# A Mamba block with feed-forward: the gate's silu at slot 17 of the chunk's own period

**Trace summary.** The page is one execution under the profiler, slowest core; times in us unless marked ns, Lnnn a source line. Parts: engine busy times, 40 slices in busy tenths (PEclk is TensorE's granted clock), DMA queues, the critical chain, the costliest instruction groups (busy, mean ns, idle before and its releaser), DMA issues.

```text
span 8312.3 us, 122937 instructions
## 1 busy us (share of the span) xinstructions
PE 7059.2 (85%) x39336; PEld 5065.6 (61%) x39336; DVE 7343.8 (88%) x9056; ACT 6336.9 (76%) x9556; POOL 6591.7 (79%) x6212
## 2 busy tenths in 40 slices
PE   5888888888888888888888888888888888888886
PEld 4566566666666666666665666666666666666655
DVE  5998998988988988988989989889889889889896
ACT  1778778778778778778777787787787787787874
POOL 1788888888878878888888888888788788888886
PEclk8899999999999999999999999999999999999998
DMA  6111111111111111111111111111111111111111
GB/s 190 43 44 51 48 44 51 48 43 51 48 43 49 46 47 48 44 50 48 45 49 48 43 50 48 43 50 48 43 49 45 47 48 44 49 48 45 49 45 32
DMA packets 489046, 416.05 MB, mean 50 GB/s; under 512 B 288834, under 2 KB 355779, under 8 KB 488404
## 3 DMA queue, kind: packets, MB, share of 16 engines
q1 hardware_dynamic: 488404, 408.19, 17.0%
HBM read 372.45 MB, written 35.65 MB: 49 GB/s over the span
## 4 chain that ended last, share of the span: by engine, by line
PE 27%; DVE 25%; issue 24%; ACT 18%; POOL 4%; DMA 1%; DVEq 1%; SPq 0%; ACTq 0%; POOLq 0%
DVE h L1116 11%; PE ps L519 7%; DVE y L1129 6%; PE ps L524 5%; ACT ps L806 4%; POOL dbu L954 3%; PE ps L601 3%; PE ps L581 2%; PE ps L476 2%; ACT hs L824 2%; ACT hs L817 2%; DVE st L1167 2%; DVE ps L1103 2%; PE ps L614 2%; DVE v L1103 1%
## 5 line engine op out<-in xcount | busy, mean ns | idle before, releaser
L954 POOL TENSOR_TENSOR dbu<-du,bb 128x512 f32<-128x512 f32 x4096 | 5155.0, 1276 | 1303.9 <-DVE h L1116 1294.0
L1116 DVE TENSOR_TENSOR_SCAN h<-ps,carry,dbu 128x512 f32<-128x512 f32 x3072 | 3834.5, 1270 | 450.5 <-ACT ps L806 303.3
L806 ACT ACTIVATE ps<-delta,a_neg 128x512 f32<-128x512 f32 x4096 | 2808.2, 690 | 1312.3 <-DVE h L1116 1302.5
L519 PEld LDWEIGHTS ps<-cst,h 128*128 128x128 f32 x16384 | 1997.7, 148 | 2394.3 <-issue 712.6
L519 PE MATMUL ps<-cst,h 128*128 128x128 f32 x16384 | 2670.6, 289 | 901.6 <-DVE y L1129 433.8
L1129 DVE SCALAR_TENSOR_TENSOR y<-ps,cs,y 128x512 f32<-128x512 f32 x1920 | 1397.5, 728 | 127.8 <-PE ps L519 126.5
L1116 DVE TENSOR_TENSOR_SCAN h<-ps,dbu 128x512 f32<-128x512 f32 x1024 | 1215.9, 1210 | 202.4 <-ACT ps L806 158.6
L524 PE MATMUL ps<-cst,hs 128*128 128x128 f32 x8192 | 1289.3, 289 | 51.3 <-ACT nrm L844 30.5
L476 PE MATMUL ps<-xn,w_in 128*128 128x512 f32 x2048 | 1131.0, 637 | 183.1 <-DVE v L1103 147.6
L524 PEld LDWEIGHTS ps<-cst,hs 128*128 128x128 f32 x8192 | 1032.3, 151 | 86.0 <-issue 84.7
L824 ACT ACTIVATE hs<-ps,cs 128x512 f32<-128x512 f32 x1024 | 690.4, 674 | 118.7 <-PE ps L519 118.5
(11 more groups left out here) (108 smaller groups left out, 7237.7 us busy)
## 6 DMA issues: line engine op xcount, KB each, us to landing
bb<-b_rows SPq DMA_DIRECT2D x1024, 256.0 KB, 3.1
xt<-in_x SPq DMA_DIRECT2D x64, 512.0 KB, 4.3
ff<-in_x SPq DMA_DIRECT2D x128, 256.0 KB, 4.0
out<-xt SPq DMA_DIRECT2D x128, 256.0 KB, 4.2
u<-in_x SPq DMA_DIRECT2D x8, 2048.0 KB, 8.1
sz<-in_x SPq DMA_DIRECT2D x8, 2048.0 KB, 10.9
b_rows<-xd SPq DMA_DIRECT2D x64, 32.0 KB, 3.2
w_in<-in_win_t SPq DMA_DIRECT2D x1, 1024.0 KB
```

Of the source, the lines that this page charges most:

```text
L519: mm = pe.transpose(turned_bank(i)[:, j * P:(j + 1) * P], state(c, n)[:, j, q * P:(q + 1) * P], ident)
L806: act.activation(decay_bank(s), delta[:, par(c), j, :], ACT.Exp, scale=a_neg[:, j, n:n + 1]).then_inc(da_set, 1)
L954: pool.tensor_tensor(dbu[:, n % 2, j, :], du[:, j, :], bb[:, a % NBB, :], ALU.mult).then_inc(dbu_set, 1)
L1116: dve.tensor_tensor_scan(state(c, n)[:, j, :], decay_bank(s), dbu[:, n % 2, j, :], 0.0 if at_start(c) else carry[:, n, j:j + 1], ALU.mult, ...
```

**Starting point.**

- time, median of 3 runs: 8311.52 us (8310.77 to 8315.86)
- the profiled execution: its time: 8314.13 us
- the profiled execution: its span: 8312.3 us
- TensorE matmul busy: 7059.2 us (85%)
- VectorE busy: 7343.8 us (88%)
- ScalarE busy: 6336.9 us (76%)
- GpSimd busy: 6591.7 us (79%)
- mean granted TensorE clock: 0.939 of full speed
- the scans on VectorE (line 1116), of the span: 3834.5 + 1215.9 us
- chain of waits: PE, DVE, issue, ACT: 27%, 25%, 24%, 18%

**Reference program.**

```python
def mamba(x, ...):
    xz = x @ in_proj_w.T + in_proj_b
    xi, z = jnp.split(xz, 2, axis=-1)
    xc = causal_conv(xi, conv_w) + conv_b        # 4 taps, per channel
    xi = jax.nn.silu(xc)
    x_dbl = xi @ x_proj_w.T                      # dt, B, C
    delta = jax.nn.softplus(dt @ dt_proj_w.T + dt_proj_b)
    # for every state n:  h = exp(delta * A) * h + delta * xi * B ;  y += h * C
    y = ys + xi * Dp
    y = y * jax.nn.silu(z)                       # the gate
    return y @ out_proj_w.T
h = layer_norm(h + mamba(h))
y = relu(h @ ffn1_w.T + ffn1_b) @ ffn2_w.T + ffn2_b
h = layer_norm(layer_norm(h + y))
out = x + x_residual + h
```

**Patch.** The call of `silu_z` leaves the front of the next chunk (slot 58) and moves into the chunk's own period, slot 17. There it comes behind the decay of slot 18 and ahead of `keep_xi` of the next chunk's third block. It still comes between the `silu_u` of its own chunk and that of the next, and the first tap that writes `v` now waits for one silu less: for the `silu_u` that reads `v`, and no longer for the `silu_z` behind it.

```diff
@@ ScalarE, front_step @@
                 if s == 51: softplus(c)
                 if s == 53: keep_c(c)
-                if s == 58: silu_z(c)
@@ ScalarE, period @@
                     if s == 25 and "scan" in parts: flush_first(c)
                     if s in (37, 39) and "scan" in parts: keep_xres(c, (s - 37) // 2)
+                    if s == 17 and "scan" in parts: silu_z(c)
                     if "end" in parts: end_step(after(c, -2), s, "front" not in parts)
@@ VectorE, tap @@
                 if k == 0:
-                    wait(dve, silu_set, c, 2, 0)
+                    wait(dve, silu_set, c, 2, -1)
```

**After the run.** The edit hardly moved the run time (-0.16%).

| | before | after |
|---|---|---|
| time, median of 12 runs each | 8316.55 us (8290.83 to 8329.60) | 8304.94 us (8301.01 to 8309.56) |
| ratio, with its 95% interval | | 0.9984 (0.9976 to 0.9992) |
| span of the profiled execution | 8312.3 us | 8304.6 us |
| from the first scan to the last | 8029.1 us | 8014.5 us |
| mean granted TensorE clock | 0.939 | 0.952 |

A forecast was written before the change was run, and what follows sets the result against it. Around slots 58 to 63 ScalarE and TensorE were taken as almost tied, with TensorE limiting the gain once the silu left. Sum: 8311.5 - 20 (periods) - 2 (start) + 10 (slot 17) = 8300 us, range 8255 to 8330.

The forecast's parts named there:

- VectorE's 2.74 us wait, 62 times: Slots 58 to 63: VectorE's scan idles behind the gate's silu and two table loads on ScalarE, 169.8 us in all.
- TensorE takes most of the hole back: Slots 57 to 63: TensorE works almost without pause, so little of VectorE's 2.74 us idle time lies on the path.
- The period can shorten only by TensorE's 0.31 us: Behind the silu at slots 57 to 62, TensorE waits for VectorE once, 0.31 us; 63 periods give 20 us.
- A slip of 0.1 to 0.2 us: Slot 17: the moved silu delays ScalarE's copy of xi and decay, so the scan slips; about 10 us over 63 periods.
- the two terms: Gain of 20 us where the silu left slot 58, and loss of about 10 us where it went, slot 17.
- The start of the kernel: Ahead of the periods, the start may give up to 3 us more; counted as 2 us in the sum.

**Why the prediction was right, and which of its terms were too small.**

The prediction was 8300 us (8255 to 8330), a gain below 0.2%; measured were 8304.94 us, 0.9984 (0.9976 to 0.9992) of before. The main cause of the small outcome is that TensorE was tied with ScalarE in the slots that the silu left: with 2.5 us a period less work for TensorE there (the four bias matmuls of the second feed-forward product left out), the very same move was worth 163 us; with them it is worth 12 us. Of the 163 us about 100 come from the slots where the silu stood and where it went (1.57 us a period, against a loss of 0.02 with the bias in), the rest from fewer falls of TensorE's clock.

- That VectorE's 2.74 us wait, 62 times, belongs to the silu although its row names TensorE: right. After the change the row is gone, with TensorE's work unchanged, and before it the scan started 0.13 us after the end of ScalarE's decay each time.
- That TensorE takes most of the hole back: right. VectorE's scans win 2.84 us at slot 60 and lose 1.25 us at slot 61, waiting for the feed-forward product, and 1.06 us more at slots 63 to 1, behind the transpose of x. With the silu left out of the kernel altogether the time fell by only 40 us, where 62 holes of 2.74 us make 170 us.
- "The period can shorten only by TensorE's 0.31 us": a term that was mis-sized. It measured 0.53 us. The 0.31 us was the idle time in TensorE's matmul row; the weight load in front of that matmul had been held for 0.55 us. From the scan of slot 58 to the last transpose of x TensorE's path became shorter by 0.52 us (14.43 to 13.92 us, mean of 60 periods), so the longer figure was the one to count. The row of the weight loads, which the prediction did not read:

```profile
4079.29 0.42 PEld L519 LDWEIGHTS ps<-cst,h 128*128 128x128 f32 x4 [0.55 <-DVE y L1129]
```

- "A slip of 0.1 to 0.2 us" at slot 17: also mis-sized, 0.55 us. It was reckoned from one period; in the periods that do not begin a sequence it was 0.38 us, and in the 15 that do 1.05 us, of which 0.49 comes back at slots 52 and 53. In those 15, ScalarE first waits 1.02 us for TensorE's projection, 0.46 in the others, and its table load starts 0.5 us later after the scan of slot 16 (2.65 and 2.15 us). TensorE ran at the lower clock for 3.3 us between slots 8 and 17 of these periods, before the change for 0.7 us. The timed runs are 30 us apart, 8304.94 us with the silu at slot 17 and 8274.70 us with no silu of z at all; by the traces 24 of that is slot 17, and 5 lie ahead of the first scan.
- So the two terms were -20 and +10 us in the prediction, and are about -33 and +27 us by the traces (0.53 and 0.55 - 0.12 us over 63 periods). They nearly cancel. The rest, 0.15 us a period or 9 us, is a third term that the prediction did not have: in the trace after the change TensorE's granted clock falls between slots 50 and 60 in 42 of 60 middle periods, before in 48, and a period that has the fall in only one of the two traces is 1.3 to 1.4 us longer there. The sum came out near because both errors were of a size and of opposite sign, not because each step held: that part was luck.
- The start of the kernel: 2 to 3 us were allowed for the silu that leaves it. In the profiled execution the first scan came 6.7 us later than before, in those of the experiments 1.2 to 3.4 us later. The delay is not the silu's: the last matmul of the input's group statistics, ahead of any silu, ended 11.0 us later (148.7 for 137.6 us). From there to the first scan it was 54.1 us instead of 58.4; other executions took 56.4 and 56.5 us without this silu in the start and 56.6 to 58.6 with it. So by these few executions the term has the forecast's sign and about its size, and the spread of the start hides it.

Why TensorE's clock is low for longer ahead of slot 17 in the first period of a sequence stays open.

The silu with its two table loads holds ScalarE for 4.5 us at either place; the difference in price is the work that VectorE and TensorE have beside it. ScalarE activation tables: per-element evaluation and per-set limits, a page of the Trainium skill, section "What a function is on this engine", puts two functions of different sets one load of 1283 ns apart; every load of this trace took 1.28 us, so the trace agrees.

**What to carry to other kernels.**

A hole on the busiest engine is worth what the next engine in line can give: before moving its cause, follow the tied engine's own row through the same slots to the next point where the others wait for it, and read for TensorE the idle time of its weight loads. If that engine is busy throughout, lighten it first, or do both at once: here each alone gave 12 and 49 us, and the two together 211 us, part of which came through TensorE's clock. At the new place, subtract the backlog that stands behind the moved work on its engine, for every kind of period, not for one.

**What was not expected of the hardware.**

Where TensorE limits, one fall of its granted clock costs a period 1.3 to 1.7 us (slots 50 to 60: 23.0 to 23.1 us at 1.00 of full speed, 24.4 to 24.8 us at 0.93, the levels within being 1.00 and 0.50, so 2.4 and 1.2 GHz). How many periods are hit differs between executions of one and the same kernel: with the silu at both slots, 37 of 60 in one that took 8330 us, 25 of 60 in one on another chip that took 8303 us. TensorE: Matmul & The Clock Gate, a page of the Trainium skill, Part 1, gives the clock gate these two settings, 1.2 and 2.4 GHz, and says that the count of matmuls at the lower one varies from run to run. The traces show the same two levels, and a time at the lower one that differs between runs. The spread of 27 us is larger than the gain of this change.

A longer stall of TensorE where it has slack goes with fewer falls later. At slot 19 TensorE's longest wait is 2.4 us in the mean with no silu at slot 17, and 3.6 us with one. The mean granted clock is 0.949 to 0.955 in all executions with a silu at slot 17 (the kernel after, with the silu at both slots, and after without the bias), and 0.934 to 0.946 in all without one (the kernel before, with no silu of z, and before without the bias). With the silu at both slots the kernel took 8302 us, 13 us less than before on the same chip, though slot 19 slipped by 0.46 us in each period; in its execution of 8303 us the scans come 0.48 us a period earlier at slot 58 than before the change. The coincidence was measured, not how the stall brings it about.
